# Eight one-hots of an attention step built on ScalarE, the ties of a top-k settled one feed-forward step earlier, and seven output stores in place of twenty-five

## The chip, the cores and the metric

The kernel runs on one core of a Trainium2 chip. The metric is the device time of one launch, in microseconds (us). Engines: PE is the matrix engine (TensorE), DVE VectorE, ACT ScalarE, POOL GpSimd, SP the SyncE queue that issues DMAs.

## What is computed

Four layers on 3125 nodes of 256 features, with 50000 edges sorted by destination. Each layer adds its result to `x`:

```python
x = x + gcn(layernorm(x))              # two graph convolutions
x = x + mixture_of_experts(layernorm(x))
x = x + graph_attention(layernorm(x))  # below
x = x + routed_ffn(layernorm(x))       # below
```

The last two are the ones that the change touches:

```python
# graph attention, 8 heads of 32; edges point src -> dst
logits = einsum('ehd,ehd->eh', q[dst], k[src]) / sqrt(32)
expv   = exp(logits - segment_max(logits, dst)[dst])
attn   = expv / segment_sum(expv, dst)[dst]
agg    = segment_sum(attn[:, :, None] * v[src], dst)
out    = layernorm(z + gelu(agg + z @ Wskip)) * gamma + beta

# routed feed-forward: only the nodes with the largest weights are kept
weights = x @ wr + br                      # one number a node
keep    = the largest of them; of equal weights the first
out[keep] = (gelu(x @ w1 + b1) @ w2 + b2)[keep] * weights[keep]
```

## The kernel before, in words

Nodes stand as 26 blocks of 128 partitions (`BLOCKS`), of which 24 are full (`FULL`) and the 25th holds 53 nodes.

**The attention phase** (lines 1857 to 2263) handles 416 slots of 128 edges. The edges of a slot all end in one block of nodes. The work goes in 26 steps of 16 slots (`U`), and the loop runs over `i`; in pass `i` it fetches for step `i`, scans for step `c = i - 1` and sums for step `e = i - 2`. All engines run lists written out by hand, and semaphores tie them together:

- POOL issues one gather for each slot, 416 in all (L1930): 128 rows of keys and values from DRAM into a ring of 38 slots.
- PE selects the query rows of a slot by a one-hot matrix `oht` (`fetch`, L1964), turns small matrices for the segment maximum (L2004, L2010, L2020, L2028, L2038), and adds messages into the block's sum (`sum_up`, L1985 and L1987): the weights of that matmul are the one-hot `oh[:, k, :]` of slot `k`, with a 1 where `lane == dl`, `dl` being an edge's node within its block. `lane` holds 0 to 127 along each row, and `dl` is one number a partition.
- DVE multiplies queries by keys (`multiply`, L2109), reduces them (`reduce`, L2118), runs the scans of the segment maximum (L2160, L2166, L2207, L2214), builds `oht` for the next step (`turned_one_hots`, L2127), rescales the sum that a block carries over (L2232), builds the messages (`message`, L2146), and builds `oh` in two halves of 8 slots (`one_hots`, L2133): the first half between the two last scans, the second at the end of a pass.
- ACT copies a block's running sum out of PSUM before each slot (`take`, L2057), and does the exponentials and small copies between (L2070, L2077, L2082, L2088, L2094).

PE waits before slot `k` of a step for the half of `oh` that it is in, and for ACT's copies up to the second slot before. DVE's rescaling (L2232) waits for the last sum of the step before. The two one-hot halves are

```python
nc.vector.tensor_tensor(oh[:, at, :], lane[:, :].unsqueeze(1).broadcast_to([P, U // 2, P]),
                        dl[:, ...].unsqueeze(2).broadcast_to([P, U // 2, P]), ALU.is_equal)
```

**The routed feed-forward** (from L2474) runs in 13 steps (`PAIRS`) of two blocks, the last of one block. A PE step is 8 groups of matmuls into the hidden layer (`r_ps_h`, L2531), whose GELU ACT takes (L2599), and for each block 8 matmuls back (`r_ps_y`, L2543), which ACT copies (L2606) and POOL gives its bias (L2642). Meanwhile DVE counts for each node how many weights are larger (L2665, 26 times), and then settles ties by three round trips over PE: it turns a column of maxima (`turn_top`, L2551), shares the one maximum (`share_top`, L2555), and counts ties by two small matmuls (`count_ties`, L2559 and L2560). These stand at the twelfth step (`TIE_AT = PAIRS - 2`): before its hidden matmuls, in their middle, and behind them. From the counts DVE makes `coef` (L2695) and then adds each block's result to `X` (`add_y`, L2702), and SP stores each block as it is ready (L2629 in a loop of 24, L2632 the last 53 rows).

Of the kernel before, what the change touches and what calls it, by code (L numbers as in the profile page):

```python
# [6 lines left out]
P = 128  # L7
# [37 lines left out]
def gnn_program(nc, a, out):  # L45
# [41 lines left out]
    with ExitStack() as top:  # L87
# [1542 lines left out]
        with ExitStack() as sum_ph:  # L1630
# [231 lines left out]
            with ExitStack() as ph:  # L1862
# [8 lines left out]
                for room, size in zip(carves, (EARLY, LATE, BLOCKS * D)):  # L1871
# [40 lines left out]
                 factors, grow_set, corrected, less_set, weight_set, oh_ready, msg_set, product, taken,  # L1912
# [4 lines left out]
                     "weight_set", "oh_ready", "msg_set", "product", "taken", "cleared", "blank_set"))  # L1917
# [34 lines left out]
                def _(pe):  # L1952
# [19 lines left out]
                    def sum_up(c, lo, hi):  # L1972
                        if not 0 <= c < STEPS:
                            return
                        for k in range(lo, hi):
                            s = U * c + k
                            if k % 8 == 0:
                                banks["at"] = load_at(1, s, 8, PE_ONLY, 3 * BANK)
                                banks["ahead"] = load_at(2, s, 8, PE_ONLY, 3 * BANK)
                            if k == 0:  # L1980
                                pe.wait_ge(corrected, c + 1)
                            pe.wait_ge(oh_ready, 2 * c + 1 + k // (U // 2))
                            wait_count(pe, taken, s - 1)
# [60 lines left out]
                def _(act):  # L2044
# [14 lines left out]

                    act.wait_ge(blank_set, 1)  # L2060
                    act.wait_ge(cleared, 9)
                    for i in range(STEPS + 2):
# [9 lines left out]
                        take(e, 9, 11)  # L2072
# [5 lines left out]
                        take(e, 12, 13)  # L2078
                        if on:
# [4 lines left out]
                        take(e, 14, 16)  # L2084
# [15 lines left out]
                def _(dve):  # L2100
# [29 lines left out]
                    def one_hots(c, half):  # L2130
                        wait_count(dve, product, U * (c - 1) + U // 2 * (half + 1))
                        at = slice(U // 2 * half, U // 2 * (half + 1))
                        nc.vector.tensor_tensor(oh[:, at, :], lane[:, :].unsqueeze(1).broadcast_to([P, U // 2, P]),  # L2133
                                                dl[:, U * c + U // 2 * half:U * c + U // 2 * (half + 1)].unsqueeze(2)
                                                .broadcast_to([P, U // 2, P]), ALU.is_equal).then_inc(oh_ready, 1)
# [15 lines left out]
                    def step(i):  # L2151
# [58 lines left out]
                        if on:  # L2210
                            one_hots(c, 0)
                        if on:
# [29 lines left out]
                        if on:  # L2242
                            one_hots(c, 1)
# [221 lines left out]
        with ExitStack() as ph:  # L2465
# [8 lines left out]
            with ExitStack() as ph2:  # L2474
# [29 lines left out]
                TIE_AT = PAIRS - 2  # L2504
# [8 lines left out]
                def _(pe):  # L2513
# [9 lines left out]
                    def step(n, blocks=2, weave=False, ties=False):  # L2523
                        if weave:
                            pe.wait_ge(zt_set, 2 * n + 2)
                        for h in range(FC):
                            if ties and h == FC // 2:
                                share_top()
# [8 lines left out]
                        if ties:  # L2537
                            count_ties()
                        for m in range(blocks):
                            wait_count(pe, y_copied, 2 * n + m - 1)  # L2540
# [32 lines left out]
                    turn_top()  # L2573
                    step(TIE_AT, ties=True)
                    step(PAIRS - 1, LAST)
# [45 lines left out]
                def _(sp):  # L2621
# [5 lines left out]
                    with sp.Fori(0, FULL) as b:  # L2627
                        sp.wait_ge(x_set, b + 1)
                        sp.dma_start(out[bass.ds(b * P, P), :], X[:, bass.ds(b, 1), :].rearrange("p o f -> p (o f)"))\  # L2629
                            .then_inc(x_out, 16)  # L2630
                    sp.wait_ge(x_set, FULL + 1)
                    sp.dma_start(out[FULL * P:N, :], X[0:TAIL, FULL, :]).then_inc(x_out, 16)  # L2632
                    sp.wait_ge(x_out, 16 * (FULL + 1))
# [97 lines left out]
```

## Time and profile before

| what | us |
|---|---|
| median of 3 runs | 1933.16 (1932.35 to 1934.48) |
| the profiled execution, its own time | 1934.41 |
| span of the profiled execution, first to last instruction | 1931.8 |
| share of the span in which PE, DVE, ACT, POOL are busy | 82%, 67%, 34%, 38% |
| the attention phase's gathers, first to last | 1014.36 to 1609.24 |
| the routed feed-forward on PE | from 1736.8 |
| last store issued | 1927.42 |

The windows give, for a stretch from one time to another, the busy time of each engine with its number of instructions. The trace has start and duration of every instruction on one time axis. A row's bracket says how long the engine had stood idle before it and who released it; "issue" is time in which it waited for nothing that the profile shows, such as the loading of registers. PE's matmuls are pipelined, so that neighbouring rows overlap. PEclk is the clock that TensorE was granted, as a share of full speed.

### The profile page before, as it was taken

Reading aid. Unit: us, or ns where it says so; the run is one execution under the profiler, and the core shown is the slowest. Engines: PE = TensorE matmul, PEld = TensorE weight load, DVE = VectorE, ACT = ScalarE, POOL = GpSimd, SP = SyncE. Lnnn points to the kernel's source line nnn. Section 1 sums busy time; section 2 is a strip of 40 time slices with the busy share of each in tenths; the row PEclk is TensorE's granted clock in tenths of the full one; section 3 lists DMA queues with packets and bytes.
Section 4 is the critical chain, followed back from the end, with each engine's and each line's share of the span. In section 5 each row is a group of like instructions: output and inputs, shape, how many; then the busy total and the mean of one; then the engine's idle time right before and its main releaser. Section 6 shows DMA issues by size and latency. Waiting matters only on the chain. (4 is left out here: it accounts for less than half of the span.)

```text
span 1931.8 us, 34510 instructions
## 1 busy us (share of the span) xinstructions
PE 1589.4 (82%) x9047; PEld 1146.7 (59%) x9048; DVE 1294.8 (67%) x2641; ACT 652.0 (34%) x1593; POOL 728.4 (38%) x749
## 2 busy tenths in 40 slices
PE   3499999799977399996886888888888888719997
PEld 2367777566646266664673555555555555518886
DVE  8789666512235622223886889899889887784983
ACT  3465555510005022221340333333333323646332
POOL 7300000003000122222707777777777772644010
PEclk9699999999985599998896999999999999869999
DMA  5322223135582012222638777777777772400001
GB/s 157 29 103 120 114 113 122 52 135 187 190 305 71 14 63 65 65 62 69 197 130 235 214 216 212 208 217 207 213 203 210 208 213 72 126 1 37 0 0 66
DMA packets 111145, 252.36 MB, mean 131 GB/s; under 512 B 23358, under 2 KB 62643, under 8 KB 110587
## 3 DMA queue, kind: packets, MB, share of 16 engines
q0 software_dynamic: 39456, 126.82, 23.6%
q1 hardware_dynamic: 62895, 115.31, 17.3%
q10 hardware_dynamic: 8652, 8.43, 1.5%
q8 instruction: 78, 1.28, 0.3%
q14 instruction: 64, 0.52, 0.1%
HBM read 198.15 MB, written 52.75 MB: 130 GB/s over the span
## 5 line engine op out<-in xcount | busy, mean ns | idle before, releaser
L1987 PE MATMUL a_pm<-a_msg,a_oh 128*128 128x264 f32 x832 | 287.3, 460 | 0.1
L2057 ACT ACTIVATE a_total<-a_pm x416 | 162.5, 391 | 364.1 <-PE a_pm L1987 331.1
L1930 POOL DMA_INDIRECT early<-kv_d,src_i x198 | 220.5, 1113 | 105.8 <-issue 59.2
L1964 PE MATMUL a_pq<-a_Q,a_oht 128*128 x1248 | 204.5, 298 | 44.1 <-DVE a_oht L2127 24.4
L1964 PEld LDWEIGHTS a_pq<-a_Q,a_oht 128*128 128x128 bf16 x1248 | 125.3, 102 | 134.7 <-issue 102.0
L311 PE MATMUL b_pc<-G,X 128*128 128x384 bf16 x925 | 196.4, 326 | 0.0
L575 ACT ACTIVATE X<-b_pb 128x400 bf16<-128x400 f32 x296 | 148.5, 504 | 107.9 <-PE b_pb L915 107.6
L747 DVE TENSOR_TENSOR early<-iota_k,slot_key 128x1600 bf16<-128x1600 bf16 x148 | 146.5, 990 | 53.4 <-PE b_pb L915 53.2
L915 PE MATMUL b_pb<-early,oh_b 128*128 128x200 bf16 x1184 | 153.2, 253 | 13.2 <-DVE early L747 11.2
L1930 POOL DMA_INDIRECT X<-kv_d,src_i x130 | 147.6, 1136 | 39.6 <-issue 39.0
L1987 PEld LDWEIGHTS a_pm<-a_msg,a_oh 128*128 128x128 f32 x832 | 135.8, 205 | 32.0 <-issue 7.0
L2118 DVE TENSOR_REDUCE a_L<-a_qk 128x16 f32<-128x512 f32 x208 | 139.8, 672 | 2.1 <-issue 0.2
L915 PEld LDWEIGHTS b_pb<-early,oh_b 128*128 x1184 | 109.6, 98 | 50.8 <-issue 16.1
L311 PE MATMUL e_pc<-G3b,c_ring 128*128 128x384 bf16 x825 | 139.5, 326 | 0.0
L1195 POOL MEMSET X<- 128x512 f32 x1 | 0.5, 525 | 345.0 <-PE e_pc L311 345.0
L1490 POOL DMA_INDIRECT m_zin<-z_d,m_node_at x56 | 53.2, 950 | 203.0 <-PE m_pz L1508 168.8
L1985 PE MATMUL a_pm<-a_none,identb 128*128 128x4 bf16 x416 | 72.7, 175 | 54.1 <-issue 23.7
L1930 POOL DMA_INDIRECT late<-kv_d,src_i x88 | 100.3, 1139 | 26.8 <-issue 26.5
L311 PEld LDWEIGHTS e_pc<-G3b,c_ring 128*128 128x128 bf16 x825 | 80.8, 98 | 49.5
L1586 DVE TENSOR_TENSOR m_hid<-m_ph,m_b 128x512 f32<-128x512 f32 x56 | 38.7, 692 | 103.7 <-PE m_ph L1515 103.7
L1515 PE MATMUL m_ph<-m_w,m_zt 128*128 x224 | 107.2, 601 | 0.0
L1530 PE MATMUL m_py<-m_w,m_ht 128*128 x448 | 106.0, 380 | 0.8 <-ACT m_ht L1567 0.8
(419 smaller groups left out, 3030.4 us busy)
## 6 DMA issues: line engine op xcount, KB each, us to landing
cg_d<-X SPq DMA_DIRECT2D x33, 800.0 KB, 3.4
c_ring<-cg_d SPq DMA_DIRECT2D x33, 800.0 KB, 4.4
a_dlrow<-dlr_d SPq DMA_DIRECT2D x26, 512.0 KB, 5.9
m_w<-in_L_ffn_W SPq DMA_DIRECT2D x16, 512.0 KB, 9.6
y_d<-m_y SPq DMA_DIRECT2D x56, 128.0 KB, 1.7
kv_d<-a_kv SPq DMA_DIRECT2D x26, 260.0 KB, 2.2
a_brk<-brk_d SPq DMA_DIRECT2D x416, 4.0 KB
X<-in_x ACTq DMA_DIRECT2D x2, 3072.0 KB
```

Of the source, the lines that this page charges most:

```text
L311: last = nc.tensor.matmul(pc[n % 2][:, 0:PARTS * HID], counts[:, a_, :], G3[:, a_, :], start=(a_ == 0), stop=(a_ == SB - 1))
L575: nc.scalar.activation(c_held[:, j % HELD, :, lo:lo + NPB * W].rearrange("p a (s w) -> p s a w", w=W), pb[n % 4][:, 0:NPB * KEYS].rearrang ...
L747: nc.vector.tensor_tensor(key_ring[:, u % 4, :, :].rearrange("p n (c d) -> p n c d", d=2), iota_k[:, :].rearrange("p (c d) -> p c d", d=2) ...
L915: last = nc.tensor.matmul(pb[n % 4][:, s * KEYS:(s + 1) * KEYS], oh_b[:, h * P:][:, bass.ds(at[k], P)], key_ring[:, u % 4, 2 * k + h, :], ...
L1515: last = nc.tensor.matmul(phid[k][:, :], zt[:, k, c, :], w1[:, bass.ds(at + c * EH, EH)], start=(c == 0), stop=(c == KC - 1))
L1530: last = nc.tensor.matmul(py[k][:, 0:D], ht[:, k, c, :], w2[:, bass.ds(at + c * D, D)], start=(c == 0), stop=(c == HC - 1))
L1930: pool.indirect_dma_start(kvr[g % KV // 2][:, g % 2, :], None, kv_d[:, :], bass.IndirectOffsetOnAxis(ap=src_i[:, g:g + 1], axis=0))\
L1964: done = nc.tensor.matmul(pq[p % PQ][:, k, :], oht[:, i % 2, 2 * j + k, :], q_rows[:, m * D:][:, bass.ds(where[k], D)], start=(k == 0 and ...
L1985: nc.tensor.matmul(pm[:, VW:][:, bass.ds(banks["ahead"][k % 8], 4)], identb[:, :], none[:, 0:4], start=True, stop=False, skip_group_check= ...
L1987: nc.tensor.matmul(pm[:, bass.ds(banks["at"][k % 8], VW)], oh[:, k, :], msg[:, s % MSGS, :], start=False, stop=False, skip_group_check=Tru ...
L2057: nc.scalar.activation(total[:, bass.ds(banks["to"][k % 8], VW)], pm[:, bass.ds(banks["of"][k % 8], VW)], ACT.Copy).then_inc(taken, 1)
L2118: nc.vector.tensor_reduce(L[:, i % 2, 2 * j:2 * j + 2, :], qk[:, p % 2, :, :].rearrange("p k (n d) -> p k n d", d=HD), AX.X, ALU.add)\
```

## The change

Three things. In the attention phase the first half of `oh` is built on ACT: for each of its 8 slots an ACTIVATE with Abs gives `|dl - lane|`, and one ACTIVATE with Relu over all 8 gives `relu(1 - |dl - lane|)`, which is 1 where they are equal and 0 elsewhere. The Abs go in pairs between ACT's copies, the Relu between the last two copies of a pass; DVE keeps the second half. In the feed-forward the tie round trips move to the eleventh step and each by half a phase. The stores of 24 full blocks go in six DMAs of 6, 6, 5, 3, 2 and 2 blocks.

```diff
@@ tensor: sum_up
-                            pe.wait_ge(oh_ready, 2 * c + 1 + k // (U // 2))
+                            pe.wait_ge(oh_ready if k < U // 2 else oh_rear, c + 1)
@@ scalar
+                    def apart(c, lo, hi):
+                        if not 0 <= c < STEPS:
+                            return
+                        wait_count(act, product, U * (c - 1) + U // 2)
+                        for k in range(lo, hi):
+                            nc.scalar.activation(oh[:, k, :], lane[:, :], ACT.Abs, scale=-1.0,
+                                                 bias=dl[:, U * c + k:U * c + k + 1]).then_inc(apart_set, 1)
+
+                    def one_hots(c):
+                        if not 0 <= c < STEPS:
+                            return
+                        act.wait_ge(apart_set, U // 2 * (c + 1))
+                        part = oh[:, 0:U // 2, :]
+                        nc.scalar.activation(part, part, ACT.Relu, scale=-1.0, bias=ones[:, 0:1]).then_inc(oh_ready, 1)
...
-                        take(e, 9, 11)
+                        take(e, 9, 10)
+                        apart(c, 0, 2)
+                        take(e, 10, 11)
+                        apart(c, 2, 4)
                         take(e, 11, 12)
...
                         take(e, 12, 13)
+                        apart(c, 4, 6)
...
                         take(e, 13, 14)
-                        take(e, 14, 16)
+                        apart(c, 6, 8)
+                        take(e, 14, 15)
+                        one_hots(c)
+                        take(e, 15, 16)
@@ vector
-                    def one_hots(c, half):
-                        wait_count(dve, product, U * (c - 1) + U // 2 * (half + 1))
-                        at = slice(U // 2 * half, U // 2 * (half + 1))
+                    def one_hots(c):
+                        wait_count(dve, product, U * c)
+                        at = slice(U // 2, U)
...
                         multiply(i, 4)
                         if on:
-                            one_hots(c, 0)
-                        if on:
                             dve.wait_ge(start_chain, 3 * c + 3)
...
-                            one_hots(c, 1)
+                            one_hots(c)
@@ the routed feed-forward
-                TIE_AT = PAIRS - 2
+                TIE_AT = PAIRS - 3
...
                             if ties and h == FC // 2:
-                                share_top()
+                                turn_top()
...
                         if ties:
-                            count_ties()
+                            share_top()
                         for m in range(blocks):
+                            if ties and m:
+                                count_ties()
...
                     pe.wait_ge(wt_set, 1)
-                    turn_top()
                     step(TIE_AT, ties=True)
+                    step(PAIRS - 2)
                     step(PAIRS - 1, LAST)
...
-                    with sp.Fori(0, FULL) as b:
-                        sp.wait_ge(x_set, b + 1)
-                        sp.dma_start(out[bass.ds(b * P, P), :], X[:, bass.ds(b, 1), :].rearrange("p o f -> p (o f)"))\
-                            .then_inc(x_out, 16)
+                    ends = [0, 6, 12, 17, 20, 22, FULL]
+                    for lo, hi in zip(ends, ends[1:]):
+                        sp.wait_ge(x_set, hi)
+                        sp.dma_start(rows(out[0:FULL * P, :], hi)[:, lo:hi, :], X[:, lo:hi, :]).then_inc(x_out, 16)
```

The order on DVE in the second half of an attention pass, before:

```order
L2204 TENSOR_SCALAR a_at_first<-lane,first,a_factor 8x128
L2207 SCALAR_TENSOR_TENSOR a_MT<-a_brk,a_starts,a_MT 128x128
L2109 TENSOR_TENSOR a_qk<-a_pq,X 128x512
L2133 TENSOR_TENSOR a_oh<-lane,dl 128x1024
L2214 SCALAR_TENSOR_TENSOR a_MT<-a_brk,a_starts,a_MT 128x128
L2118 TENSOR_REDUCE a_L<-a_qk 128x16
L2146 TENSOR_TENSOR a_msg<-early,a_wx 128x528
```

and now:

```order
L2226 TENSOR_SCALAR a_at_first<-lane,first,a_factor 8x128
L2229 SCALAR_TENSOR_TENSOR a_MT<-a_brk,a_starts,a_MT 128x128
L2131 TENSOR_TENSOR a_qk<-a_pq,early 128x512
L2234 SCALAR_TENSOR_TENSOR a_MT<-a_brk,a_starts,a_MT 128x128
L2140 TENSOR_REDUCE a_L<-a_qk 128x16
```

The one-hot of 128x1024 between the last two scans is gone, and nothing has taken its place; everything behind it stands as it did.

The order on ACT from the exponential of the carried factor to the exponential of the weights (`a_wx`), before:

```order
L2077 ACTIVATE a_factor<-a_grown 8x1
L2057 ISA
L2057 ACTIVATE a_total<-a_pm 128x264
L2082 ACTIVATE a_grow<-a_pb 128x8
L2057 ISA
L2057 ACTIVATE a_total<-a_pm 128x264
```

and now:

```order
L2095 ACTIVATE a_factor<-a_grown 8x1
L2057 ISA
L2057 ACTIVATE a_total<-a_pm 128x264
L2065 ACTIVATE a_oh<-lane,dl 128x128 x2
L2101 ACTIVATE a_grow<-a_pb 128x8
L2057 ISA
L2057 ACTIVATE a_total<-a_pm 128x264
L2065 ACTIVATE a_oh<-lane,dl 128x128 x2
L2057 ISA
L2057 ACTIVATE a_total<-a_pm 128x264
L2073 ACTIVATE a_oh<-a_oh,ones 128x1024
L2057 ISA
```

Two Abs now stand ahead of `a_grow`, two behind the copy that follows it, and the Relu one copy later; the other four Abs stand earlier in the pass. No table load is added on ACT: there are eight in either kernel.

The order on PE around the ties, before (the loop of the steps ends just ahead of it):

```order
L2551 MATMUL r_pt<-ident,r_top_col 1x128
L2531 MATMUL r_ps_h<-r_zt_all,late 128x256 x8
L2555 MATMUL r_pt<-r_top_one,ones 128x1
L2531 MATMUL r_ps_h<-r_zt_all,late 128x256 x8
L2559 MATMUL r_pt<-r_last_of,before 128x26
L2560 MATMUL r_pt<-r_last_of,ones 128x26
L2543 MATMUL r_ps_y<-late,r_ht 128x256 x16
```

and now:

```order
L2573 MATMUL r_pt<-ident,r_top_col 1x128
L2551 MATMUL r_ps_h<-r_zt_all,late 128x256 x8
L2577 MATMUL r_pt<-r_top_one,ones 128x1
L2565 MATMUL r_ps_y<-late,r_ht 128x256 x8
L2581 MATMUL r_pt<-r_last_of,before 128x26
L2582 MATMUL r_pt<-r_last_of,ones 128x26
L2565 MATMUL r_ps_y<-late,r_ht 128x256 x8
L2551 MATMUL r_ps_h<-r_zt_all,late 128x256 x16
L2565 MATMUL r_ps_y<-late,r_ht 128x256 x16
```

The last tie matmuls now have a block's eight matmuls of their own step and a whole further step of two blocks between them and the last, short step.

## Rows read from the trace of the kernel before

**Rows 1.** The page: span of the profiled execution.

```profile
span 1931.8 us, 34510 instructions
```

**Rows 2.** Windows: length, busy PE, PEld, DVE, ACT, POOL; PEclk, DMA share, GB/s.

```profile
1064.64:1600.14 535.50, 455.25 (x2486) 300.15 (x2485) 483.41 (x967) 165.21 (x507) 422.08 (x373) 0.94 0.74 211
1274.17:1296.57 22.40, 19.05 (x110) 12.42 (x110) 21.02 (x43) 7.15 (x23) 17.45 (x17) 1.00 0.75 215
1296.57:1320.09 23.52, 20.16 (x110) 13.21 (x109) 20.97 (x43) 7.15 (x23) 18.65 (x16) 0.93 0.75 211
1342.37:1367.22 24.85, 21.39 (x110) 14.11 (x109) 21.02 (x42) 7.14 (x23) 19.28 (x18) 0.86 0.77 224
```

**Rows 3.** Groups by line, 1064.64 to 1600.14: busy us, mean ns, idle before and releasers.

```profile
L1964 PE MATMUL a_pq<-a_Q,a_oht 128*128 x1106 | 175.6, 290 | 33.3 <-DVE a_oht L2127 19.5 <-issue 9.6
L2057 ACT ACTIVATE a_total<-a_pm x369 | 144.1, 390 | 334.4 <-PE a_pm L1987 308.3 <-issue 19.9 <-ACT a_total L2057 6.2
...
L2133 DVE TENSOR_TENSOR a_oh<-lane,dl 128x1024 f32<-128x1024 f32 x46 | 55.7, 1211 | 0.0
...
L2160 DVE TENSOR_TENSOR_SCAN a_MT<-a_brk,a_LT 128x128 f32<-128x128 f32 x23 | 9.9, 430 | 30.4 <-ACT a_LT L2094 30.4
```

**Rows 4.** Timeline of POOL: start, us, the first gather, two others, the last.

```profile
1014.36 0.95 POOL L1930 DMA_INDIRECT early<-kv_d,src_i  x1 [45.74 <-POOLq L1646]
...
1237.80 2.20 POOL L1930 DMA_INDIRECT early<-kv_d,src_i  x1 [0.30 <-issue]
...
1284.82 1.40 POOL L1930 DMA_INDIRECT early<-kv_d,src_i  x1 [0.30 <-issue]
...
1608.29 0.95 POOL L1930 DMA_INDIRECT X<-kv_d,src_i  x1 [0.30 <-issue]
```

**Rows 5.** Timeline of all engines in a pass at full clock, 1283.8 to 1294.

```profile
1283.87 1.20 DVE L2133 TENSOR_TENSOR a_oh<-lane,dl 128x1024 f32<-128x1024 f32 x1
...
1284.45 0.18 ACT L2082 ACTIVATE a_grow<-a_pb 128x8 f32<-128x8 f32 x1 [0.60 <-PE a_pb L2021]
...
1287.88 0.69 PE L1987 MATMUL a_pm<-a_msg,a_oh 128*128 128x264 f32 x2
1287.98 0.73 DVE L2127 TENSOR_SCALAR a_oht<-a_dlrow,number 128x2048 bf16<-128x2048 bf16 x1
1288.15 0.39 ACT L2057 ACTIVATE a_total<-a_pm  x1 [1.89 <-PE a_pm L1987]
...
1289.44 0.92 PE L1964 MATMUL a_pq<-a_Q,a_oht 128*128 x6 [0.87 <-DVE a_oht L2127]
...
1291.71 0.17 PE L1985 MATMUL a_pm<-a_none,identb 128*128 128x4 bf16 x1 [1.36 <-issue]
```

**Rows 6.** Groups of ACT by line over the whole span.

```profile
L2599 ACT ACTIVATE r_ht<-r_ps_h,late 128x256 f32<-128x256 f32 x96 | 45.8, 477 | 32.6 <-PE r_ps_h L2531 32.5
...
L1205 ACT ACTIVATE early<-early,dinv 128x128 f32<-128x128 f32 x25 | 7.8, 387 | 13.6 <-DVE early L1241 13.6
...
L2599 ACT ACTIVATE r_ht<-r_ps_h,late 128x128 f32<-128x128 f32 x8 | 2.9, 368 | 0.6
```

**Rows 7.** Timelines of PE, DVE, POOL and SP at the end of the program.

```profile
1888.52 7.09 PE L2543 MATMUL r_ps_y<-late,r_ht 128*128 128x256 f32 x32
...
1895.76 0.28 DVE L2680 COPY r_top_row<-r_pt 1x128 f32<-1x128 f32 x1 [20.76 <-PE r_pt L2551]
...
1904.88 0.19 DVE L2695 SCALAR_TENSOR_TENSOR r_coef<-r_above,r_weight 128x26 f32<-128x26 f32 x1
...
1906.18 14.01 DVE L2702 SCALAR_TENSOR_TENSOR X<-r_y,r_coef,X  x24 [0.15 <-issue]
...
1918.05 0.64 POOL L2642 TENSOR_TENSOR r_y<-r_y,late 128x256 f32<-128x256 f32 x1 [6.11 <-ACT r_y L2606]
...
1906.24 20.98 SPq L2629 DMA_DIRECT2D out_x<-X  x24
1927.42 0.28 SPq L2632 DMA_DIRECT2D out_x<-X  x1
```

More of the change, by code:

```diff
@@ L1911, in gnn_program @@
                  cross_chain, cross_set, starts_in, start_chain, mt_set, mt_turned, grown_set, factor_set, at_first_set,
-                 factors, grow_set, corrected, less_set, weight_set, oh_ready, msg_set, product, taken,
+                 factors, grow_set, corrected, less_set, weight_set, apart_set, oh_ready, oh_rear, msg_set, product, taken,
                  cleared, blank_set) = (sem(f"a_{n}") for n in (
@@ L1916, in gnn_program @@
                      "grown_set", "factor_set", "at_first_set", "factors", "grow_set", "corrected", "less_set",
-                     "weight_set", "oh_ready", "msg_set", "product", "taken", "cleared", "blank_set"))
+                     "weight_set", "apart_set", "oh_ready", "oh_rear", "msg_set", "product", "taken", "cleared", "blank_set"))
                 block = ph.enter_context(nc.Block())
@@ L2128, in turned_one_hots @@
                             .then_inc(oht_set, 1)
-                    def one_hots(c, half):
-                        wait_count(dve, product, U * (c - 1) + U // 2 * (half + 1))
-                        at = slice(U // 2 * half, U // 2 * (half + 1))
+                    def one_hots(c):
+                        wait_count(dve, product, U * c)
+                        at = slice(U // 2, U)
                         nc.vector.tensor_tensor(oh[:, at, :], lane[:, :].unsqueeze(1).broadcast_to([P, U // 2, P]),
-                                                dl[:, U * c + U // 2 * half:U * c + U // 2 * (half + 1)].unsqueeze(2)
-                                                .broadcast_to([P, U // 2, P]), ALU.is_equal).then_inc(oh_ready, 1)
+                                                dl[:, U * c + U // 2:U * c + U].unsqueeze(2).broadcast_to([P, U // 2, P]),
+                                                ALU.is_equal).then_inc(oh_rear, 1)
                     def message(c, lo, hi):
@@ L2626, in _ @@
                         .then_inc(every_in, 16)
-                    with sp.Fori(0, FULL) as b:
-                        sp.wait_ge(x_set, b + 1)
-                        sp.dma_start(out[bass.ds(b * P, P), :], X[:, bass.ds(b, 1), :].rearrange("p o f -> p (o f)"))\
-                            .then_inc(x_out, 16)
+                    ends = [0, 6, 12, 17, 20, 22, FULL]
+                    for lo, hi in zip(ends, ends[1:]):
+                        sp.wait_ge(x_set, hi)
+                        sp.dma_start(rows(out[0:FULL * P, :], hi)[:, lo:hi, :], X[:, lo:hi, :]).then_inc(x_out, 16)
                     sp.wait_ge(x_set, FULL + 1)
                     sp.dma_start(out[FULL * P:N, :], X[0:TAIL, FULL, :]).then_inc(x_out, 16)
-                    sp.wait_ge(x_out, 16 * (FULL + 1))
+                    sp.wait_ge(x_out, 16 * len(ends))
                 @block.gpsimd
```

## The prediction

> **What bounds the kernel now.** I read the span first [rows 1], then the windows, and took apart only the two stretches that the change touches. The profiled execution took 1934.41 us, 1.25 over the median of the runs; the sum goes against the former.
>
> *The attention phase.* In the stretch from 1064.64 to 1600.14, 23 passes of the loop, DVE is busy for 483.4 us of 535.5 and PE for 455.3, while ACT has 165.2 [rows 2]. A pass takes 23.28 us on average, but single passes come in three lengths: 22.40 at full TensorE clock, 23.52 at a granted 0.93, 24.85 at 0.86 [rows 2]. DVE is busy for the same 21.0 us in all three; only PE's busy time grows (19.05, 20.16, 21.39). So a stretch in which TensorE runs at 1.2 instead of 2.4 GHz costs the pass about 1.12 us: both engines are near the path. The wait that shows it is DVE's first scan, 30.4 us in 23 passes, behind ACT's copy of what PE turned [rows 3]. PE's own largest wait on DVE is for the turned one-hots, 19.5 us, 0.85 a pass [rows 3]; in the pass at full clock it is 0.87 [rows 5], and 1.36 us of register loading follow soon after. Together they are PE's longest pause in a pass, 2.2 us.
>
> POOL is a third engine near the path, which its 38% hides. Its gathers follow each other with 0.30 us between, from 1014.36 to 1609.24 [rows 4]: 415 distances in 593.93 us, 22.9 us for 16. An undisturbed one takes 0.95+0.30, so 20.0 a pass; the rest is stretching by DVE's work. A gather that meets the first half of the one-hots takes 1.40 in some passes (the half at 1283.87, the gather at 1284.82) and 2.20 in others [rows 4, 5].
>
> *The end.* The last tie step gives `coef` at 1905.07; then 24 adds follow in 14.01 us, 0.58 each, and SP's 24 stores in 20.98, 0.88 each [rows 7]. The last block's result is ready on POOL at 1918.69, its add ends at 1920.19, but its store leaves only at 1927.42: SP's loop of stores is the end, 7 us behind DVE.
>
> **The change, part by part.**
>
> *1. One-hots leave DVE.* 26 instructions of 1.21 us [rows 3] go, one a pass. Their starts cover some 0.07 of the neighbour, so DVE gets 1.14 a pass, 29.6 in all; but DVE does not run alone.
>
> *2. What PE can give.* With the half gone, the scan of L2214, the turned one-hots and the rescaling come 1.14 earlier. PE's 0.87 wait for the one-hots goes fully: they would be ready at 1287.57, before the last matmul pair of the step (1287.88) is through [rows 5]. Behind it nothing on PE in that pass waits for DVE, so the rest of the 1.14 turns into a wait of DVE's rescaling for PE's last sum: 0.27 a pass. PE's gain is 0.85 a pass if the low clock comes as often as now; if it never came, another 0.88 (23.28 less 22.40).
>
> *3. What the gathers can give.* Of 26 first halves 24 run while gathers are issued. The row of 1.40 loses 0.45 and that of 2.20 1.25 against 0.95 [rows 4]. Between these ends (11 and 30 us for 24) I take the sum over the trace, 24.4: fifteen are near 1.3, the others mostly near 0.46. That is 0.94 a pass, and it leaves the gathers at 22.0.
>
> The three engines allow 1.14, 0.85 to 1.73 and 0.94. I take 0.9 a pass, 23 us for 26; ends 0 (should a new wait eat it) and 28 (the gathers' 24.4, and up to 4 of the distance at which DVE now follows them).
>
> *4. ACT takes eight Abs and a Relu a pass.* The trace has neither; the nearest rows are 128x128 with a per-partition operand, 387 and 368 ns, and 477 at 128x256 [rows 6]. That is 0.109 for 128 columns, so the Relu over 1024 is 0.37+7x0.109=1.13. Eight Abs at 0.39 and the Relu are 4.2 us a pass, 110 us in all, beside ACT's 7.15 of 22.4 [rows 2]. What hides them is ACT's waiting for PE, 308 us in 23 passes [rows 3], 13.4 a pass. Place by place: the pair ahead of `a_grow` (0.78) meets a wait of 0.60 and makes it late by 0.2, and PE needs that value only behind a further sum, about a microsecond later; the Relu's 1.13 fits the 1.89 ahead of the last copy [rows 5]. The first pairs stand in gaps like these. I take 0 for ACT. If the cover failed at the pair, it would cost at most 0.2 a pass, 5 us. The waits added are PE's for the Relu, ready over 3 us before the first sum at 1291.71, and ACT's for its own Abs, some 0.1.
>
> The Trainium skill speaks against this part: "ScalarE: Activation LUTs", section "Rules for kernel authors", sends relu and its like to VectorE. Its section "What ACT_TABLE_LOAD costs" prices such an instruction at 280 ns and 0.833 a column, 0.39 for an Abs, as the rows have it. Taken as a rule on time, 4.2 us in place of 1.2 would lose 3 us a pass; it would be so only if ACT's work stood on the path, where the rows show PE ahead of it.
>
> *5. Ties one step earlier.* The counts are done long before: DVE waits 20.76 us for the first tie matmul [rows 7]. The tie matmuls are the same four, so PE's time is the same. The second pair now stands in the middle of the matmuls at 1888.52 to 1895.61, at about 1892.1, and the answer comes 1.6 us after it, so `coef` at about 1894 in place of 1905.07. The adds of the 22 blocks that are ready by then need 22x0.58=13, until 1907; then they wait for POOL, and the last starts at 1918.7 and ends at 1919.2 instead of 1920.19.
>
> *6. Seven stores.* Each costs SP one issue of about 0.3, and six are out by 1913. The last leaves at 1919.3 in place of 1927.42: 8.1 us. That one is unchanged, and so is its landing (4.4 to the end of the span). Ends: 7.2, if the last add stays where it was, and 9, if it lands faster with its queue empty.
>
> **Sum.** 1934.4 - 23 - 8.1 = 1903.3 for the profiled execution; 1.25 less for a median, 1902.
>
> **The rivals.** A measurement can tell some 0.2% (3.9 us) from no change.
>
> *A, as above: 1902.* For it: PE's and the gathers' gains come out alike.
>
> *B, the low clock becomes rare: 1897.* If PE's pause shrinks from 2.2 to 1.36 us, TensorE may keep its clock, and passes at full clock less 0.87 would be 21.5; the gathers then bound at 22.0, and DVE closes up to them: 28 instead of 23. For it: the pause that goes is PE's largest wait on another engine. Against it: where gathers bound, DVE is late again and PE waits for it as now. The Trainium skill ("TensorE: Matmul & The Clock Gate", Part 1) says the same, that activity holds the full clock.
>
> *C, ACT's list delays PE: 1918.* ACT is strictly in order, and PE's sums wait for its copies. If pairs of Abs delay the small copies by 0.6 a pass, 16 of the 23 are gone. For it: six of the places are between values that PE waits for soon. Against it: the 0.60 and 1.89 gaps.
>
> *D, slower, 1941.* The pauses get shorter but fall so that a pass meets the low clock more often. A pass of 21.55 at full clock with n low stretches is 21.55+1.12n; today n is about 0.79. The attention gains nothing from n=1.54, and the end's 8.1 is used up at n=1.82. At n=2, with DVE waiting for late turned values (0.1), it is 23.9: 16 us lost, less 8. Against it: only three of 23 passes now have two.
>
> *E, the end does not move: 1910.* The stores of six blocks keep the queue busy, or the last waits elsewhere, and only the attention gains. Against it: the last-but-one store, due at about 1912.5 with the add of the 24th block, has some 7 us before the last.
>
> **Chances.** A 0.60, B 0.14, C 0.14, D 0.04, E 0.08. Faster by over 0.2% are A, B, C and E: 0.96, of which I give 0.01 to mishaps; within it 0.02, slower 0.03, the low end of D's prices included. The range 1891 to 1915 holds A with its ends, B and E and the better half of C.
>
> **What would show it.** Right: 208 Abs near 0.39 and 26 Relus near 1.13 on ACT; passes of 21.5 and 22.6; the last gather some 24 us earlier, none of 2.2 or 1.4 between the last two scans; PE without the 0.87 wait, a wait of some 0.3 ahead of DVE's rescaling; seven stores, the last within 0.3 of the last add. Wrong: passes of 23 and more, ACT's `a_grow` late and PE waiting for it, or a last store well behind the last add.

## The result, and the profile after

| | before | after |
|---|---|---|
| median | 1933.3 us | 1883.84 us |
| lowest to highest of 4 runs | 1932.35 to 1934.48 | 1881.65 to 1884.47 |
| profiled execution | 1934.41 us | 1883.52 us |

The ratio is 0.9742 (95% interval 0.9725 to 0.9759): 49.5 us faster, where 31 were forecast and the range ended at 1891. The sign was right, the size was not, and the range was too narrow.

The page and the windows of the profile after, for the same 23 passes and for one pass at full clock and one below it (columns as in [rows 2]):

```profile
span 1881.8 us, 34563 instructions
```

```profile
1062.18:1557.57 495.39, 440.03 (x2486) 291.28 (x2485) 455.57 (x943) 241.82 (x714) 381.28 (x373) 0.98 0.77 228
1192.17:1213.37 21.20, 18.84 (x109) 12.40 (x108) 19.82 (x42) 10.32 (x32) 16.32 (x17) 1.00 0.77 228
1298.35:1320.61 22.26, 19.98 (x109) 13.26 (x108) 19.81 (x42) 10.33 (x32) 17.07 (x18) 0.92 0.78 227
```

The 23 passes take 495.39 us instead of 535.50 [rows 2]. The mean clock, 0.98 in place of 0.94, already says that this is not DVE's work alone. What comes between four marks that both traces have adds up to the whole:

| stretch | before | after | difference |
|---|---|---|---|
| start to the first scan of the second pass | 1064.64 | 1062.18 | -2.5 |
| 23 passes | 535.50 | 495.39 | -40.1 |
| to the store of `w_d` | 171.42 | 172.21 | +0.8 |
| from there to the last store | 155.86 | 147.67 | -8.2 |

The groups of the 23 passes, the same as in [rows 3], with ACT's new lines and DVE's rescaling:

```profile
L1964 PE MATMUL a_pq<-a_Q,a_oht 128*128 x1106 | 170.7, 283 | 9.6 <-issue 3.9
L1985 PE MATMUL a_pm<-a_none,identb 128*128 128x4 bf16 x368 | 63.5, 173 | 45.7 <-ACT a_total L2057 33.1 <-issue 10.9 <-DVE a_msg L2168 1.4
L2057 ACT ACTIVATE a_total<-a_pm x369 | 143.9, 390 | 232.8 <-PE a_pm L1987 204.3 <-issue 22.0 <-ACT a_total L2057 6.6
L2065 ACT ACTIVATE a_oh<-lane,dl 128x128 f32<-128x128 f32 x184 | 62.7, 391 | 0.0
L2073 ACT ACTIVATE a_oh<-a_oh,ones 128x1024 f32<-128x1024 f32 x23 | 26.2, 1140 | 0.0
L2252 DVE TENSOR_TENSOR a_pm<-a_pm,a_grow 128x264 f32 x23 | 10.2, 442 | 19.6 <-PE a_pm L1987 19.6
L2182 DVE TENSOR_TENSOR_SCAN a_MT<-a_brk,a_LT 128x128 f32<-128x128 f32 x23 | 9.5, 415 | 6.7 <-ACT a_LT L2116 6.7
```

PE's wait for the turned one-hots, 19.5 us before, is no longer among its releasers. DVE's first scan waits 6.7 us instead of 30.4. In their place DVE's rescaling waits 19.6 us for PE. The wait of PE for ACT's copies grew too, from 14.9 to 33.1; the experiments show that little of it is the new work's.

A pass at full clock, where [rows 5] showed two pauses of PE, 0.87 and 1.36 (timeline of all engines):

```profile
1265.22 0.68 ACT L2065 ACTIVATE a_oh<-lane,dl 128x128 f32<-128x128 f32 x2
...
1265.92 0.18 ACT L2101 ACTIVATE a_grow<-a_pb 128x8 f32<-128x8 f32 x1
...
1267.63 1.14 ACT L2073 ACTIVATE a_oh<-a_oh,ones 128x1024 f32<-128x1024 f32 x1
...
1268.37 0.73 DVE L2149 TENSOR_SCALAR a_oht<-a_dlrow,number 128x2048 bf16<-128x2048 bf16 x1
...
1268.92 0.69 PE L1987 MATMUL a_pm<-a_msg,a_oh 128*128 128x264 f32 x2
...
1269.83 0.92 PE L1964 MATMUL a_pq<-a_Q,a_oht 128*128 x6 [0.22 <-issue]
1270.17 0.44 DVE L2252 TENSOR_TENSOR a_pm<-a_pm,a_grow 128x264 f32 x1 [1.08 <-PE a_pm L1987]
...
1272.13 0.17 PE L1985 MATMUL a_pm<-a_none,identb 128*128 128x4 bf16 x1 [1.38 <-DVE a_msg L2168]
```

The first pause is gone, the second, of the register loads, stays. The releaser named there is an old event; what lies between are two register loads on PE's queue, of 0.61 us at 1270.49 and 0.60 at 1271.16. The pair of Abs ends as `a_grow` can start.

The last gather, and the end (timelines of POOL, DVE and SP):

```profile
1564.46 0.95 POOL L1930 DMA_INDIRECT X<-kv_d,src_i  x1 [0.30 <-issue]
...
1853.19 0.19 DVE L2717 SCALAR_TENSOR_TENSOR r_coef<-r_above,r_weight 128x26 f32<-128x26 f32 x1
...
1854.50 13.07 DVE L2724 SCALAR_TENSOR_TENSOR X<-r_y,r_coef,X  x22 [0.16 <-issue]
...
1857.41 13.62 SPq L2652 DMA_DIRECT2D out_x<-X  x6
...
1870.13 0.49 DVE L2724 SCALAR_TENSOR_TENSOR X<-r_y,r_coef,X  x1 [2.57 <-POOL r_y L2664]
...
1876.94 0.48 DVE L2724 SCALAR_TENSOR_TENSOR X<-r_y,r_coef,X 128x256 f32<-128x256 f32 x1 [6.32 <-POOL r_y L2664]
1877.45 0.26 SPq L2654 DMA_DIRECT2D out_x<-X  x1
```

The last store leaves as the last add ends, instead of 7 us behind it. The gathers end at 1565.41 instead of 1609.24: they lost 44 us, where I had given them 24 and called that a bound.

### The profile page after: what moved, and what is told of

The parts are those of the page before. It is cut to its first block and busy times, and to the rows that moved or that the text cites. A ratio compares the mean times of both kernels' runs of the same rounds, so it can differ in the third digit from the quotient of the medians.

```text
span 1881.8 us, 34563 instructions
## 1 busy us (share of the span) xinstructions
PE 1575.8 (84%) x9047; PEld 1140.3 (61%) x9048; DVE 1264.3 (67%) x2615; ACT 738.5 (39%) x1827; POOL 684.1 (36%) x749
## 5 line engine op out<-in xcount | busy, mean ns | idle before, releaser
L1987 PE MATMUL a_pm<-a_msg,a_oh 128*128 128x264 f32 x832 | 274.3, 442 | 0.1
L1930 POOL DMA_INDIRECT early<-kv_d,src_i x198 | 200.6, 1013 | 107.4 <-issue 53.0
L1964 PE MATMUL a_pq<-a_Q,a_oht 128*128 x1248 | 199.8, 292 | 19.9 <-DVE a_oht L2149 5.6
L1930 POOL DMA_INDIRECT X<-kv_d,src_i x130 | 134.0, 1031 | 39.9 <-issue 36.3
L1987 PEld LDWEIGHTS a_pm<-a_msg,a_oh 128*128 128x128 f32 x832 | 129.2, 196 | 29.6 <-issue 3.0
L311 PEld LDWEIGHTS e_pc<-G3b,c_ring 128*128 128x128 bf16 x825 | 80.8, 98 | 49.5
L311 PEld LDWEIGHTS b_pc<-G,X 128*128 128x128 bf16 x925 | 87.1, 98 | 23.4
```

Of the source, the lines that this page charges most:

```text
L311: last = nc.tensor.matmul(pc[n % 2][:, 0:PARTS * HID], counts[:, a_, :], G3[:, a_, :], start=(a_ == 0), stop=(a_ == SB - 1))
L1930: pool.indirect_dma_start(kvr[g % KV // 2][:, g % 2, :], None, kv_d[:, :], bass.IndirectOffsetOnAxis(ap=src_i[:, g:g + 1], axis=0))\
L1964: done = nc.tensor.matmul(pq[p % PQ][:, k, :], oht[:, i % 2, 2 * j + k, :], q_rows[:, m * D:][:, bass.ds(where[k], D)], start=(k == 0 and ...
```

## The experiments

**The attention part and the end, apart.** The attention change alone:

> The changed attention phase alone, ties and stores as before. Independent parts: 1933.3 - 41.3 = 1892 us, passes of 21.3 and 22.3 us as in the changed kernel. My prediction's step for this part said 1910.

Measured: 1894.71 us (1893.01 to 1899.76), ratio 0.9801 (0.9768 to 0.9834), and 496.15 us for the 23 passes. The tie and store parts alone, on the kernel before:

> The kernel before with the ties one step earlier and the seven stores, the attention phase untouched. If the two parts of the change are independent, the end gives what it gave in the changed kernel: last store about 8.2 us earlier, 1925 us. If the end only gains because the attention phase shifted it, under 4 us.

Measured: 1925.63 us, ratio 0.9965 (0.9949 to 0.998); from the store of `w_d` to the last store 147.68 us, the same as in the changed kernel. So the parts add, 39 and 8, and the miss is in attention.

**Ties or stores.** One of the two alone:

```diff
-                TIE_AT = PAIRS - 2
+                TIE_AT = PAIRS - 3
```

> The kernel before with the ties one step earlier but still 25 stores. SP's loop of 24 stores at 0.88 us begins some 11 us earlier and so ends ahead of the last block: if SP's rate was the end only because it started late, this alone gives nearly the 8 us (1926). If the number of stores is what counts, it gives under 2 us.

```diff
-                    with sp.Fori(0, FULL) as b:
-                        sp.wait_ge(x_set, b + 1)
+                    for lo, hi in zip(ends, ends[1:]):
+                        sp.wait_ge(x_set, hi)
```

> The kernel before with seven stores but ties in the twelfth step: the last add ends at 1920.2 as before and the last store follows at once, 7.2 us earlier than before: 1926. If large stores take the queue longer, the last lands late: 1928 or more.

The ties alone (with their three calls moved as in the change): 1923.93 us, ratio 0.9957 (0.9938 to 0.9975). The stores alone: 1927.12, ratio 0.997 (0.9953 to 0.9986). SP's timeline, with the ties early and single stores:

```profile
1895.30 21.80 SPq L2631 DMA_DIRECT2D out_x<-X  x24
1918.21 0.28 SPq L2634 DMA_DIRECT2D out_x<-X  x1
```

and with seven stores and the ties late:

```profile
1908.25 11.11 SPq L2630 DMA_DIRECT2D out_x<-X  x6
1919.40 0.35 SPq L2632 DMA_DIRECT2D out_x<-X  x1
```

From the store of `w_d` (1770.54 and 1770.73) that is 147.67 and 148.67 us. Either part gives nearly all 8 us: early ties let the 24 slow issues end in time, and few issues need no early ties.

**Are the gathers a bound?** On the kernel before, from slot 38 on every other gather is left out, and the slots without one use the rows that lie in the ring.

```diff
                     for g in range(SLOTS):
+                        if g >= KV and g % 2:
+                            continue
```

> The kernel before, which from slot 38 on issues only every other gather and uses what lies in the ring for the others (so half of the gathered rows are left out). Rival (the gathers and their stretching set the pace, as step 3 of my prediction had it): POOL idles half of the time and passes fall towards 22 or below, 1910 or less. Theory (PE and DVE set the pace together, POOL only follows them): passes stay at 22.3 and 23.5, the time within 4 us of 1933.

Measured: 1930.55 us, ratio 0.9998 (0.9982 to 1.0014). The windows of its 23 passes:

```profile
1063.62:1594.29 530.67, 451.39 (x2486) 296.65 (x2485) 482.80 (x967) 165.10 (x507) 203.17 (x188) 0.95 0.42 121
```

POOL's busy time is halved (422 to 203), the transfers' share too, and the passes at full clock take 22.33 us on average, against 22.31. In the kernel before, the gathers bound nothing. (The 4.8 us that the 23 passes are shorter go for the most part with a low clock in 12 of them, where the kernel before has 15; the medians do not differ.)

**DVE's time or the gathers' stretching?** To the changed kernel a DVE operation of the old length is given back at the old place. In one it has two inputs in SBUF, as the one-hots had (in two pieces), in the other it is a reduction of one.

```diff
                         multiply(i, 4)
+                        if on:
+                            wait_count(dve, spared, c)
+                            nc.vector.tensor_reduce(spare[:, :], lane[:, :].unsqueeze(1).broadcast_to([P, U // 2, P]), AX.X,
+                                                    ALU.add).then_inc(spared, 1)
```

> The changed kernel, with DVE still comparing lane and dl for the first half at the old place, in two instructions of 640 and 384 columns (1.25 us together) whose result nobody uses; ACT's one-hots stay. Both theories: the attention gain goes back, 1884 + 40 = 1924, with PE's wait for the turned one-hots back at 0.85 a pass and the low clock in most passes.

> As e6, but the added DVE work is one reduction over 1024 columns of one SBUF input (about 1.2 us), a kind beside which gathers are not stretched. Theory (DVE's time counts, through PE's wait and the clock): as slow as e6, 1920 to 1926, although the gathers keep 0.95. Rival (stretched gathers count): near the changed kernel, 1884 to 1892.

Two inputs: 1922.8 us, ratio 0.995 (0.9931 to 0.997). One input: 1923.88, ratio 0.9967 (0.9948 to 0.9986). Both lose the attention gain (the 23 passes take 531.46 and 535.59 us) and keep the end's. Groups and windows of the one with a reduction:

```profile
L2236 DVE TENSOR_REDUCE a_spare<-lane 128x8 f32<-128x1024 f32 x23 | 27.5, 1197 | 0.0
```

```profile
1063.21:1598.80 535.59, 455.28 (x2486) 300.46 (x2485) 483.00 (x966) 242.27 (x714) 409.22 (x374) 0.94 0.74 211
```

535.59 us for the 23 passes against 535.50, the same clock of 0.94, and PE's wait for the turned one-hots is back (19.3 us): what counts is 1.2 us of DVE's time ahead of them. It is also the answer on ACT's work: it is all there, 242 us in the phase, and with DVE's time given back the passes take what they took before without it.

**ACT's work taken away.** From the second step on, the Abs and the Relu are left out, and the sums use the first step's one-hots.

> The changed kernel in which ACT builds the first half of the one-hots only in the first step and leaves it as it is in the 25 others (that part of the computation is left out). If ACT's 4.2 us a pass are hidden: 1884 within 2. If they delay its copies and with them PE (PE's wait for the copies is 37 us in the changed kernel, 20 before): 5 to 15 us faster, 1870 to 1879.

Measured: 1887.45 us (1884.15 to 1890.81), ratio 0.9764 (0.9742 to 0.9787): not faster than the change, and 3.5 us above the 1884 within 2 of which it was expected. PE's wait for ACT's copies is 26.5 us in the 23 passes, against 33.1 with the work and 14.9 before. So 6.6 us of waiting came with the work, and none of it shows in the time. This run alone would not settle it, as something else got worse in it: DVE's multiply waits 8.7 us for gathers, which it does not in the changed kernel. The run with one input is the cleaner answer.

**The turned one-hots late.**

```diff
                         reduce(i, 5)
-                        turned_one_hots(i + 1)
                         if on:
...
                                                     ALU.mult).then_inc(corrected, 1)
+                        turned_one_hots(i + 1)
```

> The changed kernel with the turned one-hots of the next step built behind VectorE's rescaling instead of ahead of it; nothing else is moved. Theory (VectorE's work ahead of the turned one-hots is what the pass gains, and the granted clock follows TensorE's pause there): TensorE waits again for the turned one-hots, ahead of its pause for register loads, and the low clock returns in most passes: passes of 22.5 to 23.5 us instead of 21.54, time 1910 to 1930. Rival (the pass is bounded by VectorE's summed work, which is unchanged): passes stay at 21.5 us, time 1884.

Measured: 1962.78 us (1959.36 to 1964.88), ratio 1.0155 (1.0118 to 1.0191), slower even than before, and outside what either theory gave. PE's timeline in one pass:

```profile
1204.33 0.91 PE L1964 MATMUL a_pq<-a_Q,a_oht 128*128 x6 [2.03 <-DVE a_oht L2149]
1206.64 0.18 PE L1985 MATMUL a_pm<-a_none,identb 128*128 128x4 bf16 x1 [1.40 <-DVE a_msg L2168]
```

DVE first waits for PE's last sum (34.9 us in the phase), then PE for what DVE does behind that wait (46.8). Passes take 24.81 us at a mean clock of 0.90, and not one of the 23 is wholly at full clock. DVE's busy time is that of the change (456.4 against 455.6), so the rival, its summed work as the bound, is out.

**What the low clock follows.** In the kernel before, PE pauses for 0.86 us, fetches for 0.91 and pauses again for 1.40, and the clock falls behind that. Windows of one pass of it: up to the end of the first pause, to the end of the second, and behind it:

```profile
1194.00:1196.60 2.60, 1.74 (x11) 0.98 (x9) 2.53 (x6) 0.59 (x2) 1.98 (x3) 1.00 0.69 187
1196.60:1198.90 2.30, 0.90 (x6) 0.56 (x7) 2.27 (x5) 0.39 (x1) 1.69 (x3) 1.00 0.82 218
1199.00:1202.30 3.30, 3.30 (x12) 2.18 (x12) 3.30 (x5) 0.78 (x2) 2.69 (x3) 0.50 0.86 261
```

0.50 is the level of 1.2 GHz, 1.00 that of 2.4. Of the 23 passes 15 have such a stretch (in three of them it is twice as long); each begins within about 1 us of the restart behind the second pause. With the change it is 6 of 23, each up to 1.4 us behind the pause that is left. These counts are of one profiled execution each and scatter by some three: the run with the end alone has 15 again, the one with half of the gathers 12; the attention change alone has 6 again, and 7 without ACT's work. To see whether the pause is the cause, twelve matmuls of zeros are put ahead of the register loads, behind the fetch between the two pauses, in the kernel before and in the changed one:

```diff
+                        if j == 0 and 0 < i:
+                            for k in range(12):
+                                done = nc.tensor.matmul(pq[p % PQ][:, 0, :], identb[:, :], none[:, 0:D], start=False, stop=True,
+                                                        skip_group_check=True)
                         done.then_inc(q_set, 1)
```

> The kernel before with twelve more matmuls of zeros, 128 columns each (some 0.7 us at full clock), added to the first product of a step, which lies between TensorE's wait for the turned one-hots and its register loads. They add nothing to the result. Theory (the two pauses back to back are what the low clock follows): with work between them the passes with a low clock become fewer than the 18 of 25, and the time falls by up to 20 us, to 1913 to 1925, though TensorE has 0.7 us a pass more to do. Rival (the low clock follows the mean load or something else): 18 again, and the time rises by up to 17 us, to 1933 to 1950.

> The changed kernel with the same twelve matmuls of zeros at the same place. Theory (the pause at the register loads is short enough by itself in most passes, and TensorE now bounds the full-clock pass): the low clock stays in 7 passes or fewer, but the full-clock pass grows by up to 0.7 us from 21.2, time 1880 to 1900. Rival (TensorE has slack in a full-clock pass): passes of 21.2 us without a low one, time 1870 to 1880.

(They have 256 columns, not the 128 that the first of these says, so PE has nearly twice the 0.7 us more to do.) Before with zeros: 1923.23 us, ratio 0.9955 (0.9938 to 0.9973). After with zeros: 1888.54, ratio 0.9769 (0.973 to 0.9807). Before with zeros, PE's timeline where the register loads are, the windows of the 23 passes, the first scan and DVE's multiply for one of the three areas that hold the ring of gathered rows:

```profile
1193.34 1.47 PE L1970 MATMUL a_pq<-a_none,identb 128*128 128x256 bf16 x12
1194.93 0.17 PE L1989 MATMUL a_pm<-a_none,identb 128*128 128x4 bf16 x1
```

```profile
1064.70:1586.30 521.60, 469.55 (x2752) 309.26 (x2753) 484.01 (x968) 163.82 (x504) 409.74 (x368) 1.00 0.75 214
```

```profile
L2164 DVE TENSOR_TENSOR_SCAN a_MT<-a_brk,a_LT 128x128 f32<-128x128 f32 x24 | 10.2, 423 | 6.2 <-ACT a_LT L2098 6.1
...
L2113 DVE TENSOR_TENSOR a_qk<-a_pq,early 128x512 f32<-128x512 f32 x90 | 61.0, 677 | 10.0 <-DMA early<-kv_d,src_i 9.4 <-PE a_pq L1964 0.3
```

The zeros run while the register loads do, so that of the pause of 1.37 us less than 0.3 is left; the one of 0.85 ahead of the fetch stays. One pass of 23 still has a low clock, and the scan's wait falls from 30.4 [rows 3] to 6.1, with DVE's work and order those of before. So that wait was the low clock's price, and work in the pause takes the low clock away. This agrees with the Trainium skill ("TensorE: Matmul & The Clock Gate", section "Loop structure matters more than you think"), by which the loop nest decides whether matmuls stay warm. The gain is 10 us and not 20, as the pass at full clock grows from 22.31 to 22.60 us. In these passes DVE waits for the gathers: its multiplies wait 21.2 us for them (all three areas), where it was 3.5 in the kernel before, and POOL, with 0.30 between its gathers, has no time to spare (409.74+368x0.30=520.1 of 521.60). The changed kernel with twelve zeros is the same picture: no pass of 23 with a low clock, but passes of 21.73 instead of 21.29 us, with 18.1 us of waiting for gathers. How much of the growth is PE's added work was not separated.

With four such matmuls in the changed kernel:

> The changed kernel with four matmuls of zeros, 256 columns each (some 0.45 us at full clock), in the first product of a step. Theory (the low clock follows the pause at the register loads, and the rest of the pass has less slack than the twelve needed): 0 to 4 passes with a low clock instead of 7, the others longer by up to 0.4 us, time 1875 to 1886. Rival (four are too few): 7 again, time 1884 to 1894.

Measured: 1884.44 us (1882.49 to 1888.09), ratio 0.9752 (0.9721 to 0.9782), the change's own time. PE's timeline in one pass:

```profile
1271.52 0.17 PE L1989 MATMUL a_pm<-a_none,identb 128*128 128x4 bf16 x1 [0.93 <-DVE a_msg L2172]
```

The pause is 0.93 us instead of 1.38. One pass has a low clock, for twice as long as usual (24.96 us); the 22 others take 21.32 us, as against 21.29 without zeros. The zeros cost nothing there because they stand in what was the pause.

**The register loads.** If the pause is what counts, splitting it should help:

```diff
-                            if k % 8 == 0:
-                                banks["at"] = load_at(1, s, 8, PE_ONLY, 3 * BANK)
-                                banks["ahead"] = load_at(2, s, 8, PE_ONLY, 3 * BANK)
+                            if k % 2 == 0:
+                                banks["at"] = load_at(1, s, 2, PE_ONLY, 3 * BANK)
+                                banks["ahead"] = load_at(2, s, 2, PE_ONLY, 3 * BANK)
```

> The changed kernel with TensorE's register loads of the bank offsets taken for 2 slots at a time instead of 8, so that its pause of 1.4 us at the head of every eighth slot becomes four of some 0.4 us. Theory (the granted clock follows TensorE's longest pause; at full clock TensorE and VectorE share the bound): hardly a pass with a low clock, passes of 20.9 to 21.3 us, time 1865 to 1880. Rival (pauses cost by their sum, and the loads are no fewer): passes of 21.5 us or more, time 1884 or above.

Measured: 2046.07 us (2044.15 to 2047.35), ratio 1.0585 (1.0549 to 1.062). PE's timeline:

```profile
1201.01 0.18 PE L1985 MATMUL a_pm<-a_none,identb 128*128 128x4 bf16 x1 [1.13 <-issue]
```

The theory was wrong twice. The first time on the loads' price: in the trace a load of 2 values takes 0.54 us of PE's queue and one of 8 values 0.59, and the pause behind the fetch is 1.13 us with a pair of the one and 1.38 with a pair of the other. Eight pairs a step instead of two make the pass 27.93 us. The second time on the clock: no pause is over 1.43 us, and yet 17 of 23 passes have a low clock, mostly behind pauses of 0.5 to 0.8. The longest pause alone is therefore not what it follows; here PE stands for 24% of the time, in the changed kernel for 11%. Then the other way, one pair of 16 values a step, alone and with the four matmuls of zeros:

> The changed kernel with TensorE's register loads of the bank offsets taken once a step for 16 slots, instead of twice for 8. The run with 2 slots at a time had pauses of 1.13 us for a quarter of the values, so that a pair of loads costs by itself and not by its values. Theory (in a pass at full clock TensorE's own queue, pauses with it, sets the pace: VectorE's rescaling waits for it by 0.9 us a pass): one pause fewer shortens the pass by 0.5 to 1 us, time 1860 to 1875. Rival (VectorE's summed work and the transfers it waits for set it): the time VectorE waits for TensorE becomes a wait for something else, passes of 21.3 to 21.6 us, time 1880 to 1888.

> The changed kernel with both: one pair of loads a step, and the four matmuls of zeros. Theory: the gains add, passes of 20.6 to 21.1 us, time 1855 to 1875. Rival (VectorE holds the pass at 21 us): as with one pair of loads alone, within 3 us.

Measured: 1916.28 us, ratio 0.9911 (0.9882 to 0.994), and 1909.57, ratio 0.9881 (0.9851 to 0.9912): both slower than the change, and outside what theory and rival gave. Timeline of PE and windows of the 23 passes, the first of the two, and the windows of the second:

```profile
1195.62 0.18 PE L1985 MATMUL a_pm<-a_none,identb 128*128 128x4 bf16 x1 [2.38 <-DVE a_msg L2168]
```

```profile
1063.88:1588.47 524.59, 458.11 (x2486) 305.05 (x2485) 455.18 (x943) 241.56 (x714) 404.61 (x373) 0.93 0.75 215
```

```profile
1065.52:1583.45 517.93, 461.04 (x2578) 307.58 (x2577) 455.17 (x943) 241.24 (x714) 402.37 (x373) 0.95 0.76 218
```

There is one pause less, and the one that is left is 2.38 us, with two loads of 1.10. The clock falls in 16 of 23 passes, in twelve behind that pause and in four within it, to a mean of 0.93, and the pass is 22.81 us. The instructions of each engine are the change's. With the four zeros the pause is 1.96 and 14 of 23 passes have a low clock. That run also speaks against PE's mean load as the whole cause: PE stands for 11% of the time, as in the changed kernel (461.04 of 517.93 us busy, against 440.03 of 495.39), and has the low clock in 14 passes instead of 6. No version tried is faster than the change.

## Why the prediction was wrong in size

Two of its terms failed. Step 2 let the low clock come as often as before and so put its share at nothing, where 16.6 of the 40.1 us in the 23 passes came from it; and step 3 capped what could be gained at the gathers' 22.0 us a pass, where they take 21.2.

*Step 1, DVE's work: right.* 1.2 us a pass leave DVE, and given back they take the whole gain of attention with them (the run with one input).

*Step 2, what PE can give: its fork was decided the wrong way.* It said 0.85 a pass "if the low clock comes as often as now" and 1.73 if it never came, and the sum used the former. The wait for the turned one-hots went, as said, and with it half of PE's pause. Passes at full clock went from 22.31 us (8 of 23) to 21.29 (17 of 23). So of the 40.1 us, 23x1.02=23.5 are at full clock, forecast 23x0.85 to 0.9; the other 16.6 are the low clock, which I had at nothing. Rival B had this mechanism, with a chance of 0.14. The split is worked out from pass lengths; that the pauses bring the low clock is shown from both sides, by the zeros in the kernel before and by the long loads in the changed one. By what rule the pauses count is open.

*Step 3, the gathers as a bound at 22.0: wrong in size, and as a cap.* It gave them 24.4 us, for the stretches beside the first halves, and took those beside the second halves as they were. These went as well (22 gathers over 1.5 us before, 3 now), and the gathers gained 43.8. A gather and its distance are 1.02+0.30=1.32 us now, so that 16 of them take 21.2 us and not 22.0, just under the 21.3 of a pass at full clock. Why the second half stretches them so seldom now is open. Nor were they the bound that step made of them: with half of them gone from the kernel before nothing moves, and DVE's multiply followed the end of its gathers by 3.8 us in the third step and by 8.4 in the last, so they ran away from it. I had booked that lead as a reserve instead of reading it as a sign that they did not bind. They are near all the same, and bind where they are stretched and the low clock is gone, as in the two runs with twelve zeros. This step also capped B at 28 us; without it B's own numbers, 1.73 a pass for 26, give 45 and, with the end's 8.1, about 1880 for a median: 4 us from what was measured. So two steps failed together, and the cap hid what the fork was worth.

*The wait behind it: mis-sized.* I had DVE's rescaling wait 0.27 a pass, 1.14 less PE's 0.87; it is 0.85. The 0.87 lies in PE's queue behind the last sum of the step, on which the rescaling waits, so it could not be taken off. In the trace of before that sum ends at 1288.57 [rows 5] and the rescaling starts at 1288.77: 0.2 of slack against 1.14. Whether this wait costs the pass anything, no run shows.

*Step 4, ACT: right.* Abs 391 ns, Relu 1140, against 0.39 and 1.13 forecast; `a_grow` starts as the pair ends. Rival C is out: with the work there and DVE's time given back the passes take 535.59 us, against 535.50 without it, and with the work taken away the time is 1887, no better. Taken by itself the trace agrees with the rule of the Trainium skill ("ScalarE: Activation LUTs", section "Rules for kernel authors"): 1.21 us on VectorE became 4.2 on ScalarE. Read as a rule on the kernel's time it did not hold here, as ACT's work is not on the path.

*Steps 5 and 6, the end: right.* Counted from the store of `w_d`, `coef` comes at 123.4 us where 1894 meant 122.4, and the last store gains 8.2 against 8.1. What I did not see is that either part alone would do.

*Rivals D and E are out.* E fails with the end's 8.2. D, more low stretches, did not come with the change, but the late turned one-hots (23 of 23 passes) and the long loads (16) show that its mechanism is real.

*Open:* what holds a pass at full clock at 21.3 us. It is not ACT's work, nor the gathers, for which DVE does not wait in the changed kernel, though their 21.2 us are just under it. The four zeros say nothing on PE's work, as they stand in its pause. DVE is busy for 19.82 of 21.20 and waits for PE's last sum for 0.85; which link of that loop is the tight one was not tried. Open too is the first 2.5 us, of which 1.2 stand ahead of the first gather, where nothing was changed.

## What to carry to other kernels

Where a trace shows a wait next to the longest pause of TensorE, and passes with and without a low clock, price the change twice and look at what the pause becomes before choosing: here that was a third of the gain. Before an engine is used as a cap, ask whether its consumer waits for it at all, and what the change does to its own pace; a cap that is wrong hides the value of everything above it. When a filler is put into a pause, read how much of the pause is left. Of two edits to one tail, price each alone.

## What the runs showed that I had not expected

- A register load on PE's queue costs mostly by itself: 0.54 us for 2 values, 0.59 for 8, 1.10 for 16. Matmuls already in the queue run meanwhile: with twelve of zeros ahead of a pair of loads less than 0.3 of 1.37 us was left as a pause.
- The low clock answers to how PE's pauses lie. Of 23 passes, with the pause ahead of the last fetch and the one at the register loads:

| run | pauses in most passes, us | passes with a low clock |
|---|---|---|
| before | 0.86 and 1.37 | 15 |
| turned one-hots late | 2.03 and 1.36 | 23 |
| the change | 1.37 | 6 |
| one pair of loads | 2.39 | 16 |
| one pair of loads, four zeros | 1.96 | 14 |
| the change, four zeros | 0.93 | 1 |
| before, twelve zeros | 0.85 and under 0.3 | 1 |
| the change, twelve zeros | under 0.3 | 0 |
| eight pairs of loads | seven of 0.5 to 1.3 | 17 |

A low stretch costs this pass 1.0 to 1.3 us. One more thing stood out:

- Of the 416 gathers 38 took over 1.5 us before, 4 with the change, 24 with the reduction given back. In the kernel before, 16 of the 38 stood beside the first half of the one-hots and 22 beside the second, which the change leaves on DVE; with it 3 stand there, with the reduction 24 there and none beside the reduction, which takes as long. This agrees with the Trainium skill ("SBUF — State Buffer", section "Who interferes with whom"), by which a DVE instruction with two SBUF inputs contends with a GpSimd instruction that reads SBUF, and a reduction does not. Why the second half stretches 22 or 24 gathers in one kernel and 3 in another is open; presumably it depends on where a gather starts beside it. In the kernel before the stretching cost nothing; with the zeros in it, and the low clock gone, DVE waited for them.
